# An audio tower on eight cores: wide Newton steps, hand-loaded ScalarE tables, per-slot waits, and part of a state multiply on GpSimd

## The edit

Eight of the 32 products with C (pairs 2, 6, 10 and 14 of each stream) are done by GpSimd; for these ScalarE copies the two C rows from the bank to SBUF, twice for each stream, and pairs 10 and 14 use the copies of pairs 2 and 6, so that TensorE spreads C four times fewer. The Newton steps take all columns at once, in two instructions in place of one for each column, and the separate row of halves is dropped. ScalarE's table sets are loaded by hand in three places: at the start, before the first tanh, and before the first gelu. The copy of B's rows for stream 1 waits for the slot's own last use in place of all of them, and the decays of stream 1 start two steps earlier. All five step lists are reordered; the cores' arithmetic is otherwise the same. Of the lists, only the loads and GpSimd's are shown.

```diff
--- before.py
+++ after.py
+C_ON_POOL = (2, 6)
...
-        T_in.0 WL.0.0 T_in.1 WL.0.1 WL.0.2 WL.0.3 WL.1.0 WL.1.1 WL.1.2 WL.1.3 WL.2.0 WL.2.1 WL.2.2 WL.2.3 WL.3.0 WL.3.1 WI WO WL.3.2 WL.3.3 WL.4.0 WL.4.1 TAB
...
+        T_in.0 WL.0.0 T_in.1 WL.0.1 WL.0.2 WL.0.3 WL.1.0 WL.1.1 WL.1.2 WL.1.3 WL.2.0 WL.2.1 WL.2.2 WL.2.3 WI WL.3.0 WL.3.1 WL.3.2 WL.3.3 WL.4.0 WO WL.4.1
+        WL.4.2 TAB WL.4.3 LOOKUP H.0.0 Y2.0.0 H.0.1 Y2.0.1 H.0.2 Y2.0.2 H.0.3 Y2.0.3 H.0.4 Y2.0.4 H.0.5 Y2.0.5 H.0.6 Y2.0.6 H.0.7 Y2.0.7 H.1.0 Y2.1.0 H.1.1
...
-        MB.0.0 MB.0.1 MB.0.2 MB.0.3 MB.0.4 MB.0.5 MB.0.6 MB.0.7 MB.0.8 MB.0.9 MB.0.10 MB.0.11 MB.0.12 MB.0.13 MB.0.14 MB.0.15 MB.0.16 MB.0.17 MB.0.18 MB.0.19
...
+        MB.0.0 MB.0.1 MB.0.2 MB.0.3 MB.0.4 MB.0.5 MB.0.6 MB.0.7 MB.0.8 MB.0.9 MC.0.2 MB.0.10 MB.0.11 MB.0.12 MB.0.13 MB.0.14 MB.0.15 MB.0.16 MB.0.17 MB.0.18
+        MB.0.19 MC.0.6 MB.0.20 MB.0.21 MB.0.22 MB.0.23 MB.0.24 MB.0.25 MC.0.10 MB.0.26 MB.0.27 MB.0.28 MB.0.29 MB.0.30 MB.0.31 MC.0.14 MB.1.0 MB.1.1 MB.1.2
+        MB.1.3 MB.1.4 MB.1.5 MB.1.6 MB.1.7 MB.1.8 MB.1.9 MC.1.2 MB.1.10 MB.1.11 MB.1.12 MB.1.13 MB.1.14 MB.1.15 MB.1.16 MB.1.17 MB.1.18 MB.1.19 MC.1.6 MB.1.20
+        MB.1.21 Gl.0.0 MB.1.22 MB.1.23 MB.1.24 MB.1.25 MC.1.10 MB.1.26 MB.1.27 MB.1.28 MB.1.29 Gl.0.1 MC.1.14 MB.1.30 MB.1.31 KV.0.0 LOOKUP KV.0.1 X1.0 Gl.1.0
+        Gl.1.1 H.0.0 X1.1 H.0.1 KV.1.0 KV.1.1 H.0.2 H.0.3 H.0.4 H.0.5 H.1.0 H.1.1 H.1.2 H.1.3 H.1.4 H.1.5 H.0.6 H.1.6 H.0.7 H.1.7
...
+        c_rows = [w_exact[:, 2048 + 500 * n:2048 + 500 * (n + 1)] for n in range(len(C_ON_POOL))]
...
+        def on_pool(i):
+            return i % GROUPS in C_ON_POOL
+
+        def spread_for(i):
+            return i < GROUPS or not on_pool(i)
+
+        PAIRS = STEPS // 2
+        spreads = lambda b, i: sum(spread_for(n) for n in range(PAIRS)) * b + sum(spread_for(n) for n in range(i + 1))
+        dve_products = lambda i: sum(not on_pool(n) for n in range(i + 1))
+        pool_products = lambda b, i: sum(on_pool(n) for n in range(PAIRS)) * b + sum(on_pool(n) for n in range(i + 1))
+        c_copies = lambda b, i: len(C_ON_POOL) * b + sum(on_pool(n) for n in range(i + 1))
+
+        def product_done(eng, b, i):
+            if on_pool(i):
+                eng.wait_ge(mulc_pool, pool_products(b, i))
+            else:
+                eng.wait_ge(mulc_dve[b], 2 * dve_products(i))
...
-                if i > 0:
-                    pe.wait_ge(mulc_dve[b], 2 * i)
-                elif b > 0:
-                    pe.wait_ge(mulc_dve[b - 1], STEPS)
+                elif i == 0:
+                    pe.wait_ge(mulc_dve[b - 1], 2 * dve_products(PAIRS - 1))
+                else:
+                    before = max(n for n in range(i) if spread_for(n))
+                    if on_pool(before):
+                        pe.wait_ge(c_act, c_copies(b, before))
+                    else:
+                        pe.wait_ge(mulc_dve[b], 2 * dve_products(before))
                 spread(CBANK, b, NS + 2 * (i % GROUPS)).then_inc(c_ps[b], 1)
...
-                pe.wait_ge(mulc_dve[b], 2 * (i + 1))
+                product_done(pe, b, i)
...
+            LOG_EXP, EXP_TANH, GELU_TANH = "natural_log_exp_and_others", "exp_and_others", "gelu_apprx_tanh_and_others"
+
+            def table(*sets):
+
+                if seen.get("table") not in sets:
+                    act.preload_act_table_set(sets[0])
+                    seen["table"] = sets[0]
+
+            def exp_table():
+                if seen.get("log steps", 0) < STREAMS:
+                    table(LOG_EXP)
+                else:
+                    table(EXP_TANH, LOG_EXP)
...
             def softmax(b, c):
                 take(mx_dve[b])
+                exp_table()
...
+                table(LOG_EXP)
+                seen["log steps"] = seen.get("log steps", 0) + 1
...
-                if b > 0 and g == 0:
-
-                    act.wait_ge(mulb_pool[b - 1], STEPS)
+                if b > 0:
+
+                    act.wait_ge(mulb_pool[b - 1], HALF + 2 * g + 2)
                 A(bb[:, 2 * g:2 * g + 2, :].rearrange("p a n -> p (a n)"), bank[BBANK][:, 0:2 * SEQ], ACT.Copy).then_inc(bb_act[b], 1)
+
+            def copy_c(b, i):
+                if on_pool(i):
+                    act.wait_ge(c_ps[b], spreads(b, i))
+                    if b > 0:
+
+                        act.wait_ge(mulc_pool, pool_products(b - 1, i + GROUPS))
+                    A(c_rows[C_ON_POOL.index(i)], bank[CBANK][:, 0:2 * SEQ], ACT.Copy).then_inc(c_act, 1)
...
-                        act.wait_ge(scan_dve[b - 1], STEPS)
+                        act.wait_ge(scan_dve[b - 1], STEPS - 2)
...
             def silu_tanh(b, j, c):
 
                 take(g_ps[b])
+                table(EXP_TANH, GELU_TANH)
...
+                table(GELU_TANH)
...
+                if m == 4 and i == 2:
+
+                    act.wait_ge(mulc_pool, pool_products(1, PAIRS - 1))
...
-            def rsqrt(w, half, y, t, columns):
+            def rsqrt(w, y, t):
 
                 then(V.tensor_scalar(y.bitcast(i32), w.bitcast(i32), -0.5, RSQRT_SEED, ALU.mult, ALU.add))
                 for again in (True, True, False):
-                    for n in range(columns):
-                        v = slice(n, n + 1)
-                        link(V.scalar_tensor_tensor(t[:, v], y[:, v], half[:, v], y[:, v], ALU.mult, ALU.mult))
-                    after()
+                    then(V.scalar_tensor_tensor(t, y, -0.5, y, ALU.mult, ALU.mult))
+                    then(V.tensor_tensor(t, t, w, ALU.mult))
                     last = link(V.scalar_tensor_tensor(y, t, 1.5, y, ALU.add, ALU.mult))
...
-                    link(V.tensor_scalar(rB[b][:, 3, v], mv[b][:, :, 1], -0.5 * k, -0.5 * eps, ALU.mult, ALU.add))
                 after()
                 columns = NT * len(norms)
-                w, y, t, half = (rB[b][:, r, 0:columns] for r in range(4))
-                seen["scales", b] = rsqrt(w, half, y, t, columns)
+                seen["scales", b] = rsqrt(*(rB[b][:, r, 0:columns] for r in range(3)))
...
             def mul_c(b, i):
-                take(c_ps[b])
+                dve.wait_ge(c_ps[b], spreads(b, i))
                 dve.wait_ge(scan_dve[b], 2 * (i + 1))
-                c_rows = bank[CBANK][:, 0:2 * SEQ].unsqueeze(1).to_broadcast([P, 2, 2 * SEQ])
+                c_bank = bank[CBANK][:, 0:2 * SEQ].unsqueeze(1).to_broadcast([P, 2, 2 * SEQ])
                 v = slots(b, i).rearrange("p (n t) -> p n t", n=2)
-                V.tensor_tensor(v, v, c_rows, ALU.mult).then_inc(mulc_dve[b], 2)
+                V.tensor_tensor(v, v, c_bank, ALU.mult).then_inc(mulc_dve[b], 2)
...
+                if i > 0 and not on_pool(i - 1):
...
+            def mul_c(b, i):
+                pool.wait_ge(scan_dve[b], 2 * (i + 1))
+                pool.wait_ge(c_act, c_copies(b, i % GROUPS))
+                v = sx_pairs[b][(b * PAIRS + i) % (SLOTS // 2)].rearrange("p n s t -> p n (s t)")
+                rows = c_rows[C_ON_POOL.index(i % GROUPS)].unsqueeze(1).to_broadcast([P, 2, 2 * SEQ])
+                G.tensor_tensor(v, v, rows, ALU.mult).then_inc(mulc_pool, 1)
...
```

More of the change, by code:

```diff
@@ L29 @@
[L29 to L32, removed]
@@ L33 @@
[L33 to L35 removed]
+        T_s.0.0 T_s.0.1 T_s.0.2 T_v.0 T_s.0.3 T_v.1 T_e.0.0 T_e.0.1 T_e.0.2 T_e.0.3 T_h.0.0 T_h.0.1 T_s.1.0 T_s.1.1 F_z.0.0 F_z.0.1 F_p.0 F_b.0 F_d.0.0 WM.0
@@ new lines @@
+        F_d.0.1 T_s.1.2 T_s.1.3 BB.0.0 BB.0.1 BB.0.2 C.0.0 BB.0.3 BB.0.4 C.0.1 T_e.1.0 BB.0.5 T_e.1.1 SUM.0.0 C.0.2 T_e.1.2 T_e.1.3 SUM.0.1 C.0.3 T_h.1.0
+        BB.0.6 WM.1 T_h.1.1 SUM.0.2 C.0.4 BB.0.7 F_z.1.0 F_z.1.1 SUM.0.3 SUM.0.4 C.0.5 C.0.6 F_p.1 C.0.7 SUM.0.5 F_b.1 SUM.0.6 C.0.8 SUM.0.7 BB.1.0 C.0.9
+        SUM.0.8 BB.1.1 BB.1.2 F_d.1.0 WM.2 BB.1.3 F_d.1.1 SUM.0.9 C.0.11 SUM.0.10 BB.1.4 SUM.0.11 C.0.12 BB.1.5 C.0.13 SUM.0.12 SUM.0.13 C.0.15 C.1.0 SUM.0.14
+        SUM.0.15 C.1.1 SUM.1.0 C.1.2 C.1.3 SUM.1.1 SUM.1.2 C.1.4 BB.1.6 A_t.0.0 BB.1.7 SUM.1.3 C.1.5 GU.0.0.0 SUM.1.4 C.1.6 A_t.0.1 GU.0.0.1 GU.0.0.2 SUM.1.5
@@ new lines @@
+        C.1.7 GU.0.0.3 GU.0.1.0 SUM.1.6 GU.0.1.1 SUM.1.7 C.1.8 C.1.9 SUM.1.8 GU.0.1.2 GU.0.1.3 Qp.0.0.0 Qp.0.0.1 C.1.11 SUM.1.9 SUM.1.10 Dn.0.0 Qp.0.1.0
+        C.1.12 Qp.0.1.1 SUM.1.11 C.1.13 Dn.0.1 C.1.15 SUM.1.12 X_t.0.0 X_t.0.1 SUM.1.13 SUM.1.14 WF SUM.1.15 KV.0.0 KV.0.1 LOOKUP A_t.1.0 A_t.1.1 GU.1.0.0
+        GU.1.0.1 GU.1.0.2 GU.1.0.3 GU.1.1.0 Qt.0.0 Qt.0.1 GU.1.1.1 Qp.1.0.0 A1.0 GU.1.1.2 GU.1.1.3 O.0.0 Qp.1.0.1 O.0.1 Dn.1.0 Qp.1.1.0 Qp.1.1.1 X2_t.0.0
+        X2_t.0.1 Dn.1.1 H.0.0 H.0.1 H.0.2 X_t.1.0 X_t.1.1 H.0.3 KV.1.0 KV.1.1 Qt.1.0 Y2.0.0 Y2.0.1 Qt.1.1 A1.1 H.0.4 H.0.5 O.1.0 O.1.1 H.0.6 Y2.0.2 Y2.0.3
@@ L36 @@
+        H.0.7 X2_t.1.0 X2_t.1.1 Y2.0.4 H.1.0 H.1.1 H.1.2 H.1.3 H.1.4 Y2.0.5 Y2.1.0 Y2.1.1 H.1.5 Y2.1.2 Y2.1.3 H.1.6 H.1.7 Y2.1.4 Y2.1.5 Y2.0.6 Y2.1.6 Y2.1.7
+        Y2.0.7
         """,
     ACT: """
```

(33 more changed lines are left out.)

29 lines of the change are left out of this document (3 added, 26 removed).

## What the kernel has to compute

```python
def _L0_attn_ref(input, W_dt_in, W_dt_out, b_dt_out, W_B, W_C, D, A_log):
    A = -jnp.exp(A_log)                                   # 512 x 16
    B = jnp.einsum('bsh,nh->bsn', input, W_B)
    C = jnp.einsum('bsh,nh->bsn', input, W_C)
    dt = jax.nn.softplus(jnp.einsum('bsr,hr->bsh', jnp.einsum('bsh,rh->bsr', input, W_dt_in), W_dt_out) + b_dt_out)
    A_disc = jnp.exp(A[None, None] * dt[..., None])
    B_disc = dt[..., None] * B[:, :, None, :]
    def step(x, t):
        a_t, b_t, c_t, u_t = t
        x = a_t * x + b_t * u_t[..., None]                # 16 states for each of 512 channels
        return (x, jnp.einsum('bn,bhn->bh', c_t, x) + D * u_t)
    ...
h = _L0_tok_ref(x)                                        # softmax attention over channels, 250 x 512 out
h = h + _L0_attn_ref(_layernorm(h), ...)                  # the state space above
h = h + _L0_ffn_ref(_layernorm(h), ...)                   # RMS norm, ternary weights, silu(gate) * up, down
h = h + _L1_attn_ref(_layernorm(h), ...)                  # K and V rotary, column gates on Q, out projection
h = h + _L1_ffn_ref(_layernorm(h), ...)                   # gelu on a grid, 2048 wide
```

## The kernel as it stood

| | |
|---|---|
| median of 3 runs (lowest, highest) | 395.15 us (394.05, 395.35) |
| the profiled execution: its time, its span | 390.52 us, 388.7 us |
| PE busy, weight loads busy | 298.8 us (77%), 202.0 us (52%) |
| DVE busy | 278.7 us (72%) |
| ACT busy | 239.8 us (62%) |
| POOL busy | 140.8 us (36%) |
| span of the 8 cores | 382.9 to 388.7 us |

### One profiled run, no edit

How to read it: one execution, slowest core, us unless ns; L and a number is a source line. 1 busy time by engine, 2 the same in 40 slices (tenths; PEclk the granted TensorE clock), 3 DMA queues, 4 the chain that set the end, 5 groups by cost and what they waited for, 6 DMA issues and landing times.

```text
span 388.7 us, 4357 instructions; the slowest of 8 cores (382.9 to 388.7 us)
## 1 busy us (share of the span) xinstructions
PE 298.8 (77%) x1432; PEld 202.0 (52%) x1432; DVE 278.7 (72%) x476; ACT 239.8 (62%) x399; POOL 140.8 (36%) x172
## 2 busy tenths in 40 slices
PE   0868947867373435678869919999999999999994
PEld 0353515545262324465456717468657548578772
DVE  1344899989999999998989998767876423562112
ACT  0256399987798879999799995156555412114330
POOL 1000009538237228244285922262130244414420
PEclk9989996885676556567887869999999999999999
DMA  7990000236066059811205530000000000000003
GB/s 158 275 334 32 3 0 1 108 110 216 0 217 214 3 164 324 269 33 77 108 1 131 154 148 2 0 0 1 2 0 2 1 0 3 0 2 0 2 0 110
DMA packets 6660, 31.11 MB, mean 80 GB/s; under 512 B 876, under 2 KB 1376, under 8 KB 3818
## 3 DMA queue, kind: packets, MB, share of 16 engines
...
...
## 4 chain that ended last, share of the span: by engine, by line
PE 36%; DVE 7%; ACT 5%; issue 2%; DVEq 0%; ACTq 0%
PE bank L693 7%; PE bank L620 7%; PE bank L672 5%; PE bank L573 4%; PE bank L653 4%; PE bank L633 3%; PE bank L594 3%; DVE sbuf L1032 1%; ACT stage L921 1%; ACT w L914 1%; DVE pm L1070 1%; PE bank L642 1%; DVE tbuf L1082 1%; DVE tbuf L1076 1%; PE bank L584 1%
## 5 line engine op out<-in xcount | busy, mean ns | idle before, releaser
L508 PE MATMUL bank<-bc,pick 96*128 96x250 bf16 x96 | 23.2, 344 | 52.7 <-DVE sbuf L1032 27.0
L1252 POOL TENSOR_TENSOR sbuf<-sbuf 128x500 f32<-128x500 f32 x24 | 32.6, 1385 | 66.9 <-DVE sbuf L1022 54.8
L1252 POOL TENSOR_TENSOR sbuf<-s1buf,sbuf 128x500 f32<-128x500 f32 x32 | 40.5, 1290 | 34.8 <-PE bank L545 25.5
L545 PE MATMUL bank<-ident,sbuf 128*125 128x128 f32 x224 | 39.7, 344 | 4.9 <-DVE sbuf L1032 4.9
L508 PEld LDWEIGHTS bank<-bc,pick 96*128 96x128 bf16 x96 | 8.5, 111 | 64.4 <-DVE sbuf L1032 31.3
L545 PEld LDWEIGHTS bank<-ident,sbuf 128*125 128x125 f32 x224 | 37.0, 254 | 7.4 <-DVE sbuf L1032 6.5
L1039 DVE TENSOR_TENSOR_SCAN sbuf<-bank,sbuf 128x1000 f32<-128x1000 f32 x16 | 35.7, 2233 | 0.2 <-POOL sbuf L1252 0.2
L1032 DVE TENSOR_TENSOR sbuf<-sbuf,bank 128x1000 f32<-128x1000 f32 x28 | 32.9, 1174 | 2.3 <-PE bank L508 1.2
L1299 POOL TENSOR_TENSOR tbuf<-tbuf 128x500 f16<-128x500 f32 x8 | 9.5, 1196 | 32.1 <-DVE tbuf L1177 32.1
L921 ACT ACTIVATE stage<-stage 128x2048 int16<-128x2048 int16 x8 | 19.9, 2488 | 0.1
L1177 DVE CAST sbuf<-sbuf 128x500 f16<-128x500 f32 x8 | 3.8, 479 | 21.8 <-ACT sbuf L884 16.0
...
## 6 DMA issues: line engine op xcount, KB each, us to landing
...
```

Of the source, the lines that this page charges most:

```text
L508: last = mm(bank[n][:, k * SEQ:(k + 1) * SEQ], one_hot, bc[b][:, :], start=True, stop=True)
L545: last = mm(bank[YBANK][0:TK, col0:col0 + P], sx[b][slot + cc][:, k * SEQ + j * TK:k * SEQ + (j + 1) * TK], ident[:, :], is_transpose=True ...
L1252: G.tensor_tensor(sx[b][step % SLOTS].rearrange("p (s n) -> p s n", s=2), dtu[b][:, c, :].unsqueeze(1).to_broadcast([P, 2, SEQ]), bb[:, 2 ...
```

## Measured

The kernel now needs 7.3% more time.

| | before | after |
|---|---|---|
| median of the slowest core | 394.6 us (392.75 to 395.35) | 423.38 us (422.95 to 423.92) |
| after : before | | 1.0728 [1.066, 1.0796] |
| profiled execution, slowest core | core 2 | core 7: 422.95 us, span 421.1 us |
| spans of its eight cores | | 388.5 to 421.1 us |

The change costs 28.8 us, 7.3%, where 8 us less was forecast.

A forecast was written before the change was run, and what follows sets the result against it. VectorE was taken to bound the first half and TensorE the second, unchanged at about 148 us. VectorE's 10.4 us saving, less about a third, plus 1 us gave about 8 us less: 387.0 us, between 381 and 393.5.

The forecast's parts named there:

- from the first key and value matmuls on TensorE is full at the full clock, the change takes nothing there: this half stays about 148 us: Second half of the span, from 240.34 us: TensorE full at full clock, its work untouched, staying about 148 us.
- about 8 us come off the first half: First half, up to the end of the scans, where VectorE sets the pace: about 8 us less in all.
- the two terms of the sum: VectorE, first half: eight products fewer, 9.4 us, and about 1 us less of Newton instructions.
- the largest term of the sum: First half: 10.4 us less on VectorE, about a third of it lost to ScalarE's limit and later slots.
- GpSimd gets eight products, 20.6 us, and can take them: GpSimd, first half: eight 128x1000 multiplies at 2.6 us, 20.6 us in all, fitting into its idle time.
- ScalarE loses 1.5 us and caps the gain: ScalarE, first half: copies add 2.3 us, table loads drop 3.8; almost full at stream 1's scans, it caps part of VectorE's gain.
- lists and slot waits start stream 1 a microsecond sooner: Start of stream 1: reordered lists and waits for single slots let it begin sooner, worth 1 us or so.
- The way named for the other side: Scans: GpSimd products delay slot refilling, eight stalls of 2.6 us, 20.6 in against 9.4 out, near 406 us; slower: chance 0.10.

The follow-up runs named there:

- small parts: Kernel before plus only wide Newton steps, hand-loaded tables and single-slot waits, with its own lists and all products on VectorE: 392.8 us, ratio 0.9997.

## Afterwards

### Why the forecast failed

**The main cause.** The changed kernel is slower because on pairs of neighbouring cores TensorE's granted clock falls from 1.00 to 0.81 within the first dense float32 key and value matmuls (128x512), 4.4 to 4.9 us after they begin, at 246 to 248 us, and stays there for 162 us, almost to the end, while TensorE is the only limit. From the first of these matmuls to the end the slowest core took 177.7 us, against 148.5 in the kernel before and 148.8 on a core of the same execution that kept its clock. 23 of 64 pairs of cores fell in the changed kernel, and at least one in 15 of 16 executions; in the kernel before 4 of 172. With those matmuls cut to an eighth of their columns 1 pair of 48 fell and the time went from 422.09 to 394.95 us on the same chip; that kernel also has a wait of 5.5 us where the stretch was, so it shows that the unbroken full-width stretch is needed, and not which property of it counts.

The Trainium skill ("TensorE: Matmul & The Clock Gate", section "Seeing it yourself") describes a peak-current limiter that takes a whole die to 13/16 of the clock once a third core of it runs dense matmuls, depends on the data, and holds while the load lasts. The level agrees with this trace, 0.81. The extent and the hold do not: cores 2 and 3 fell while 0 and 1 of the same die did not, in another execution the other way round, and each of core 0's two spells ended after 162 us, the second with TensorE still full, and in the kernel before all eight cores ran these matmuls at 1.00 (from 245 to 260 us each was busy for 14.65 of 15 us). Here the measurement decides.

**The step "from the key and value matmuls on TensorE is full at the full clock, the change takes nothing there: this half stays about 148 us".** This is the step that failed. On cores that keep their clock it is right (148.8 us). But a clock of 1.00 in one profiled execution was taken for a property of the stage, where it is a grant that this stretch can lose. Nothing is added to TensorE's work there; the same instructions take 698 ns for 592.

**The step "about 8 us come off the first half".** Also wrong, and separately. Cores whose mean clock was above 0.855, so that no spell at 0.81 touched them, ended at a median of 388.6 us in the changed kernel (44 of them) and 384.95 before (160), so undisturbed it is 3.7 us slower. In its one execution without a fall it took 395.82 us, beside 393.07. The turns of the first half, each the mean over the eight cores of one profiled execution, in us; the last column has the products on GpSimd cut to a tenth of their columns:

| | before | changed | thin products |
|---|---|---|---|
| first scan of stream 0 starts | 59.7 | 63.4 | 62.4 |
| first scan of stream 1 starts | 145.2 | 152.2 | 148.3 |
| last scan ends | 231.4 | 238.6 | 234.4 |
| key and value matmuls start | 237.5 | 242.0 | 237.5 |

In a second profile of the changed kernel, in which six of the eight cores had no spell at 0.81 during the scans, they are 63.4, 151.3, 237.6 and 240.7. So the loss arises before the scans and in stream 0's scans; stream 1's take 86 us in all of them. VectorE's own row shows where its gain went. Core 2, the scan stage, before and then after (busy us and instructions of TensorE, its weight loads, VectorE, ScalarE, GpSimd; clock, DMA share, GB/s):

```profile
60.00:234.00 174.00, 114.27 (x536) 82.54 (x537) 165.20 (x192) 155.44 (x246) 88.21 (x88) 0.69 0.39 127
```

```profile
62.00:236.00 174.00, 108.18 (x537) 80.14 (x538) 163.94 (x183) 153.71 (x243) 117.27 (x96) 0.77 0.35 121
```

Products took 35.2 us of VectorE's time there before (30 of the 32) and 26.9 after (23 of the 24), 8.3 less, 9.4 over the whole span, and the Newton steps 6.5 and 4.9, 1.6 less where about 1 was counted; so the two terms of the sum were nearly right. Yet the row fell by 1.3 us only, for two reasons. The new lists moved other VectorE steps into this stage (the normalisation of stream 0 2.5 us and 1.3 more of others). And small instructions that now run beside a GpSimd instruction, a product or one of its own multiplies, grew by some 4 us together. The plainest is one float32 tensor_scalar, 673 ns before and now:

```profile
L1069 DVE TENSOR_SCALAR s1buf<-s1buf 128x1000 f32<-128x1000 f32 x1 | 1.9, 1921 | 0.0
```

1.4 us of it lie beside a GpSimd product of 128x1000, and on all eight cores it took 1916 to 1921 ns. With the products cut to a tenth of their columns it took 0.7 us again, and undisturbed cores ended 2.9 us sooner, 385.85 for 388.75; that is the price of GpSimd's time on the products. But those cores were at 384.6 us in the kernel before on the same chip. So with VectorE's saving kept whole and that price gone, the kernel is still no faster: the saving itself did not reach the end, and the largest term of the sum, two thirds of 10.4 us, was worth nothing in these lists. No run has the products moved on lists that fit both arrangements, so what the move alone is worth stays open.

**The step "GpSimd gets eight products, 20.6 us, and can take them".** It took 30: its busy time rose from 140.8 to 171.0 us. The products were sized well, 2418 ns for an estimated 2.6 us; the term left out was its own 56 multiplies, which grew from 1290 to 1482 ns (32 of them) and from 1385 to 1537 (24). The products are not what lengthened these: with them cut to a tenth the multiplies took 1416 and 1623 ns, as much in sum.

**The step "ScalarE loses 1.5 us and caps the gain".** Right in size, 239.8 to 238.1 us: three table loads fewer at 1283 ns and four copies more at 587. The Trainium skill ("ScalarE: Activation LUTs", section "What ACT_TABLE_LOAD costs") puts the load itself at about 1283 ns; by that price, the trace agrees. ScalarE is full, at 28.9 of 30 us, where stream 1 is scanned; that it capped a gain no run shows, as there was none.

**The step "lists and slot waits start stream 1 a microsecond sooner".** Wrong in direction. Stream 1's first scan starts at 152.2 us with the whole change, against 145.2 before, as the table shows. With the wide Newton steps, the tables and the slot waits alone, on the old lists, it starts at 148.0 and the first scan of all at 61.3, but there all eight cores were in a spell at 0.81 from 33 us on, so this later start is not shown to be theirs. That kernel took 392.8 us beside 392.83, ratio 0.9997 [0.9971, 1.0022], and no pair of 48 fell: these parts neither gain nor cost at the end.

**The way named for the other side,** slots that come free late and 406 us, did not happen: VectorE idled 10 us in the scan stage of the changed kernel (163.9 of 174.0 us busy) and 9 before (165.2 of 174.0). Of the 20.6 us that it put on the scans 2.9 appeared.

**What in the change brings the fall.** GpSimd's load is not needed for it: with the products at a tenth of their columns 7 of 40 pairs still fell, in 5 of 10 executions, up to 423 us. The small parts do not bring it: 0 of 48. That leaves the reordered lists, with the eight products gone from VectorE, which the kernel with thin products shares. The old lists with the products put in point to the lists, but weakly: 2 of 20 pairs fell, for 23 of 64. This is argued, not shown, as no run had the new lists alone without a stall: with all products back on VectorE and the lists kept, VectorE idled 21 to 24 us and the kernel took 416.55 us with no fall. How they bring it stays open. In three profiled executions of the changed kernel the two cores of a pair began the dense stretch within 0.7 us of each other on five pairs, which all fell, and 1.2 us or more apart on seven, none of which did; in the profiles of the kernel before and of the small parts alone the eight gaps were 1.2 to 4.3 us, and none fell. But of the 172 pairs of the kernel before 52 *ended* within 1.3 us of each other, and none of those fell, so nearness alone is not all. Nor did a pair fall that began 0.4 us apart with the products put into the old lists, or one 0.05 us apart with the stretch split in two. The other difference is what comes ahead: in the changed kernel TensorE waits some 5 us for stream 0's normalised rows before its last transposes and has been back at the full clock for 1 to 3.6 us only, against 2.5 to 5.1 before; but pairs that did not fall lie all over that range, and in the pair with 0.4 us the clock came back 0.7 us after the stretch had begun. No run tells the two apart.
